# Relation attention of a graph kernel: another way to the one-hot of the target keys, and the weighing of rows on another engine

### What is the reference?

```python
def rel_gat(W, a_s, a_d, b, mask):
    x = (node_inp @ W).reshape(N, H, D)
    es = jnp.einsum('nhd,hd->nh', x, a_s)
    ed = jnp.einsum('nhd,hd->nh', x, a_d)
    logit = jax.nn.leaky_relu(es[src] + ed[dst], NEG_SLOPE)
    logit = jnp.where(mask[:, None], logit, -1e+30)
    mx = jax.ops.segment_max(logit, dst, num_segments=N)
    ...
    p = jnp.exp(logit - mx[dst]) * mask[:, None]
    den = jax.ops.segment_sum(p, dst, num_segments=N)
    alpha = p / jnp.where(den > 0, den, 1.0)[dst]
    msg = alpha[..., None] * x[src]
    out = jax.ops.segment_sum(msg, dst, num_segments=N)
    ...
```

### Which lines change?

`keyT` comes from one VectorE comparison of the spread keys with the partition's number plus one, and no longer from two ScalarE passes. `keyhot` is `keyT` turned back: TensorE multiplies each 128x128 block with the identity into a new PSUM tile, and ScalarE copies the four blocks of a group to SBUF with one instruction. GpSimd makes no comparisons any more; it weighs the rows, which VectorE did. The sums stand one group later in TensorE's loop and the additions one group later in VectorE's. The table of keys with edges on partitions, its transposes in the phase ahead, and the ScalarE copies from it are gone.

```diff
--- before.py
+++ after.py
@@ -320,8 +320,6 @@
         pe.wait_ge(row, 3)
     elif kind == "index":
         pe.wait_ge(S.s_made, INDEX)
-    elif kind == "key":
-        pe.wait_ge(S.s_made, KEY)
     elif kind == "src":
         pe.wait_ge(row, 16 * KC)
     else:
@@ -627,9 +625,6 @@
 
         by_step = lambda t, kc: t[:, :].rearrange("e (s k) -> e k s", k=kc)
         moves = []
-        for k in range(0, KKC, 4):
-            n = min(4, KKC - k)
-            moves.append(("key", [key[:, v, :] for v in range(k, k + n)], by_step(K.key, KKC)[:, k:k + n, :]))
         for k in range(0, KC, 4):
             moves.append(("src", [step[:, v, 0, :] for v in range(k, k + 4)], by_step(K.src, KC)[:, k:k + 4, :]))
         for k in range(0, KC, 4):
@@ -988,10 +983,8 @@
         S2 = 2 * H
         xe = flat(K.outside[:, :, :])[:, 0:RG * U * XW].rearrange("p (b u c) -> p b u c", b=RG, u=U)
         keyrow = ph.sb("keyrow", [P, RG, U * P], BF16)
-        away = ph.sb("away", [P, U * P])
         keyT = ph.sb("keyT", [P, RG, U * P], BF16)
         dv = ph.sb("dv", [P, U, S2])
-        keys = ph.sb("keys", [P, RG, U])
         keyhot = ph.sb("keyhot", [P, RG, U, P])
         logit = ph.sb("logit", [P, U, H])
         leaky = ph.sb("leaky", [P, U, H])
@@ -999,11 +992,12 @@
         p = ph.sb("p", [P, RG, U, H])
         px = ph.sb("px", [P, 2, U, XR])
         dst_ps = [ph.ps(f"dst_ps{b}", [P, U, TERMS * S2]) for b in range(2)]
+        hot_ps = [ph.ps(f"hot_ps{b}", [P, U, P]) for b in range(2)]
         sum_ps = [[ph.ps(f"sum_ps{b}{q}", [P, 2, XR]) for q in range(U // 2)] for b in range(2)]
         s_xe = [ph.sem(f"xe{b}") for b in range(RG)]
         s_kr = [ph.sem(f"kr{b}") for b in range(RG)]
-        s_key, s_kh, s_away, s_kT, s_dst, s_sc, s_arg, s_p, s_px, s_sum, s_acc = (
-            ph.sem(n) for n in ("key", "kh", "away", "kT", "dst", "sc", "arg", "p", "px", "sum", "acc"))
+        s_kh, s_hot, s_kT, s_dst, s_sc, s_arg, s_p, s_px, s_sum, s_acc = (
+            ph.sem(n) for n in ("kh", "hot", "kT", "dst", "sc", "arg", "p", "px", "sum", "acc"))
         block = ph.block()
         key = T.key.rearrange("(j u) e -> j (u e)", u=U)
 
@@ -1021,21 +1015,27 @@
 
         @block.gpsimd
         def _(pool):
-            def keyhots(j, b):
-                if past(j, RG):
-                    pool.wait_ge(s_sum, (j - RG + 1) * U)
-                pool.wait_ge(s_key, j + 1)
+            def weigh(j, b):
+                pool.wait_ge(s_p, j + 1)
+                if past(j, 2):
+                    pool.wait_ge(s_sum, (j - 1) * U)
                 settle(pool, K)
-                for u in range(U):
-                    pool.tensor_scalar(keyhot[:, b, u, :], K.ramp[:, 1:P + 1], keys[:, b, u:u + 1], None,
-                                       ALU.is_equal).then_inc(s_kh, 1)
-
-            pipeline(pool, GROUPS, RG, [(1, keyhots)])
+                pool.tensor_tensor(px[:, b % 2, :, :].rearrange("p u (h s) -> p u h s", h=H),
+                                   xe[:, b, :, 0:XR].rearrange("p u (h s) -> p u h s", h=H),
+                                   p[:, b, :, :].unsqueeze(3).to_broadcast([P, U, H, HW]), ALU.mult).then_inc(s_px, 1)
+
+            pipeline(pool, GROUPS, RG, [(0, weigh)])
 
         @block.vector
         def _(dve):
 
-            windows = Windows(nc, dve, mybir.EngineType.DVE, K.reg_kw, KWINDOWS - 1, U, 2 * RG, 6)
+            windows = Windows(nc, dve, mybir.EngineType.DVE, K.reg_kw, KWINDOWS - 1, U, 2 * RG, 7)
+
+            def spread(j, b):
+                dve.wait_ge(s_kr[b], filled(j, b, RG, 16))
+                if past(j, RG):
+                    dve.wait_ge(s_hot, j - RG + 1)
+                dve.tensor_scalar(keyT[:, b, :], keyrow[:, b, :], K.part1[:, 0:1], None, ALU.is_equal).then_inc(s_kT, 1)
 
             def select(j, b, step):
                 if step == -1:
@@ -1057,14 +1057,6 @@
                         dve.wait_ge(s_p, j - RG + 1)
                     dve.tensor_tensor(arg[:, b, :, :], leaky[:, :, :], dv[:, :, H:S2], ALU.subtract).then_inc(s_arg, 1)
 
-            def weigh(j, b):
-                dve.wait_ge(s_p, j + 1)
-                if past(j, 2):
-                    dve.wait_ge(s_sum, (j - 1) * U)
-                dve.tensor_tensor(px[:, b % 2, :, :].rearrange("p u (h s) -> p u h s", h=H),
-                                  xe[:, b, :, 0:XR].rearrange("p u (h s) -> p u h s", h=H),
-                                  p[:, b, :, :].unsqueeze(3).to_broadcast([P, U, H, HW]), ALU.mult).then_inc(s_px, 1)
-
             def add(j, b, u, w):
                 dve.wait_ge(s_sum, j * U + u // 2 * 2 + 2)
                 if u or past(j, 1):
@@ -1074,17 +1066,17 @@
 
             def tick(t, h, has):
                 slot = lambda skew: (h - skew) % RG
-                if has(6):
-                    w = windows.of(t - 6, (h - 6) % (2 * RG))
+                if has(7):
+                    w = windows.of(t - 7, (h - 7) % (2 * RG))
                 for u in range(U):
-                    if has(6):
-                        add(t - 6, slot(6), u, w[u])
-                    if has(4) and u == 1:
-                        weigh(t - 4, slot(4))
+                    if has(7):
+                        add(t - 7, slot(7), u, w[u])
+                    if has(1) and u == U - 1:
+                        spread(t - 1, slot(1))
                     if has(3):
                         select(t - 3, slot(3), u - 1)
 
-            ticks(dve, GROUPS, 2 * RG, 6, tick)
+            ticks(dve, GROUPS, 2 * RG, 7, tick)
             dve.wait_ge(s_acc, KSTEPS)
 
         @block.scalar
@@ -1095,28 +1087,19 @@
                     act.wait_ge(s_px, j - RG + 1)
                 act.activation(p[:, b, :, :], arg[:, b, :, :], ACT.Exp).then_inc(s_p, 1)
 
-            def keep(j, b):
-                if past(j, RG):
-                    act.wait_ge(s_kh, (j - RG + 1) * U)
-                act.activation(keys[:, b, :], K.key[:, ds(j * U, U)], ACT.Copy).then_inc(s_key, 1)
-
             def load(j, b):
                 if past(j, RG):
-                    act.wait_ge(s_away, j - RG + 1)
+                    act.wait_ge(s_kT, j - RG + 1)
                     settle(act, K)
                 act.dma_start(keyrow[:, b, :], key[ds(j, 1), :].to_broadcast([P, U * P])).then_inc(s_kr[b], 16)
 
-            def spread(j, b):
-                act.wait_ge(s_kr[b], filled(j, b, RG, 16))
-                if past(j, 1):
-                    act.wait_ge(s_kT, j)
-                act.activation(away[:, :], keyrow[:, b, :], ACT.Abs, bias=K.part1[:, 0:1], scale=-1.0).then_inc(s_away, 1)
+            def keep(j, b):
+                act.wait_ge(s_hot, j + 1)
                 if past(j, RG):
-                    act.wait_ge(s_dst, j - RG + 1)
-                act.wait_ge(s_away, j + 1)
-                act.activation(keyT[:, b, :], away[:, :], ACT.Relu, bias=K.ones[:, 0:1], scale=-1.0).then_inc(s_kT, 1)
-
-            pipeline(act, GROUPS, RG, [(5, exponentials), (0, load), (2, spread), (2, keep)])
+                    act.wait_ge(s_sum, (j - RG + 1) * U)
+                act.activation(keyhot[:, b, :, :], hot_ps[b % 2][:, :, :], ACT.Copy).then_inc(s_kh, 1)
+
+            pipeline(act, GROUPS, RG, [(4, keep), (5, exponentials), (0, load)])
 
         @block.tensor
         def _(pe):
@@ -1131,9 +1114,14 @@
                     last = pe.matmul(dst_ps[b % 2][:, u, :], keyT[:, b, u * P:(u + 1) * P],
                                      K.edm[:, ds(w[u], 1), :].rearrange("k a c -> k (a c)"), start=True, stop=True)
                 last.then_inc(s_dst, 1)
+                if past(j, 2):
+                    pe.wait_ge(s_kh, j - 1)
+                for u in range(U):
+                    last = pe.matmul(hot_ps[b % 2][:, u, :], keyT[:, b, u * P:(u + 1) * P], K.identb[:, :], start=True, stop=True)
+                last.then_inc(s_hot, 1)
 
             def sums(j, b):
-                pe.wait_ge(s_kh, (j + 1) * U)
+                pe.wait_ge(s_kh, j + 1)
                 pe.wait_ge(s_px, j + 1)
                 for u in range(U):
                     if past(j, 2):
@@ -1141,7 +1129,7 @@
                     pe.matmul(sum_ps[b % 2][u // 2][:, u % 2, :], keyhot[:, b, u, :], px[:, b % 2, u, :],
                               start=True, stop=True).then_inc(s_sum, 1)
 
-            pipeline(pe, GROUPS, RG, [(2, expand), (4, sums)])
+            pipeline(pe, GROUPS, RG, [(2, expand), (5, sums)])
 
 
 def node_update(nc, K, T, acc):
@@ -1967,7 +1955,6 @@
         K.setup = Links(None, ph.sem("setup"))
         constants(nc, K)
         with Phase(nc, "l0") as l0:
-            K.key = l0.sb("key", [P, P * KKC])
             K.last, K.has = l0.sb("last", [P, TILES], I32), l0.sb("has", [P, TILES])
             K.ed, K.valid = l0.sb("ed", [P, TILES, R * H]), l0.sb("valid", [P, TILES, R])
             K.index, K.outside = l0.sb("index", [P, NB], I32), l0.sb("outside", [P, NB, R])
```

### What did one profiled run look like?

One profiled execution on the slowest core, in us unless ns is written; L12 is line 12 of the kernel. 1 busy time (PEld: TensorE's weight loads), 2 busy tenths in 40 slices (PEclk: granted clock), 3 DMA queues, 4 the chain that ended last, 5 costly groups with the idle time before them and its releaser, 6 DMA issues. The chain is left out here.

```text
span 5184.9 us, 102451 instructions
## 1 busy us (share of the span) xinstructions
PE 3324.3 (64%) x16624; PEld 2270.6 (44%) x16625; DVE 3776.1 (73%) x11391; ACT 1411.9 (27%) x2938; POOL 3803.8 (73%) x3678
## 2 busy tenths in 40 slices
PE   5322222222367676557888887778777788787868
PEld 2111111111356565534555554455554555555547
DVE  7686555556688888877877777777777777777764
ACT  3100000001566665532222222222222222222221
POOL 3677777777799998005887888888878878888870
PEclk9655555555677877778999999999999999999999
DMA  6566666664466665337888888888888888888875
GB/s 187 174 194 193 195 193 193 194 195 132 98 155 155 154 155 148 133 118 198 184 179 182 180 177 180 177 182 178 179 177 177 183 178 180 177 180 181 181 148 156
DMA packets 714037, 891.75 MB, mean 172 GB/s; under 512 B 112381, under 2 KB 544481, under 8 KB 713726
## 3 DMA queue, kind: packets, MB, share of 16 engines
q0 software_dynamic: 217200, 396.10, 37.2%
q1 hardware_dynamic: 439758, 392.80, 26.4%
q10 hardware_dynamic: 56976, 101.87, 6.4%
HBM read 652.30 MB, written 238.06 MB: 172 GB/s over the span
## 5 line engine op out<-in xcount | busy, mean ns | idle before, releaser
L1635 POOL DMA_INDIRECT sums<-msg_bsum,k_sidx x831 | 1321.8, 1591 | 286.2 <-issue 241.3
L1737 ACT ACTIVATE msg_low_ps<-msg_xs 128x512 f32<-128x512 f32 x928 | 558.0, 601 | 1985.6 <-DVE msg_xs L1706 1966.3
L1772 PEld LDWEIGHTS msg_both_ps<-msg_onehot,msg_hid 128*128 128x128 f32 x3712 | 552.1, 206 | 1217.7 <-DVE msg_bsum L1679 686.1
L1649 POOL DMA_INDIRECT msg_ga<-ab,k_bsrc x832 | 826.3, 993 | 347.1 <-issue 196.9
L1785 PE MATMUL msg_pre_ps<-msg_rw,msg_lt 128*128 128x512 f32 x1856 | 1029.3, 638 | 8.9 <-DMA msg_rw<-ab 8.9
L685 POOL DMA_INDIRECT max_xe<-rows,l_index x832 | 807.7, 971 | 261.5 <-issue 253.3
L1772 PE MATMUL msg_both_ps<-msg_onehot,msg_hid 128*128 128x64 f32 x3712 | 616.1, 292 | 514.5 <-DVE msg_bsum L1679 502.4
L1030 POOL TENSOR_SCALAR att_keyhot<-k_ramp,att_keys 128x128 f32<-128x128 f32 x1028 | 702.4, 701 | 28.7 <-ACT att_keys L1101 28.7
L1716 DVE TENSOR_TENSOR msg_hid<-msg_xs,msg_low_ps 128x512 f32<-128x512 f32 x928 | 635.0, 684 | 90.4 <-ACT msg_low_ps L1737 73.0
L1774 PE MATMUL msg_both_ps<-msg_hid,msg_same 128*128 128x256 f32 x1856 | 653.4, 436 | 0.0
L1705 DVE TENSOR_TENSOR msg_xs<-msg_pre_ps,msg_ga 128x256 f32<-128x256 f32 x928 | 389.1, 419 | 361.4 <-issue 138.2
(11 more groups left out here) (300 smaller groups left out, 5238.8 us busy)
## 6 DMA issues: line engine op xcount, KB each, us to landing
msg_rw<-ab SPq DMA_DIRECT2D x928, 128.0 KB
l_outside<-xe SPq DMA_DIRECT2D x1028, 72.0 KB, 2.6
xe<-max_xe SPq DMA_DIRECT2D x104, 576.0 KB, 3.1
max_src<-srcs ACTq DMA_DIRECT2D x104, 512.0 KB, 3.9
att_keyrow<-key ACTq DMA_DIRECT2D x257, 128.0 KB, 3.4
msg_lt<-in_efT SPq DMA_DIRECT2D x928, 32.0 KB
rows<-node_rows SPq DMA_DIRECT2D x50, 288.0 KB
max_begin<-begin ACTq DMA_DIRECT2D x104, 128.0 KB, 2.5
```

The lines of the kernel that those rows point to most:

```text
L1635: pool.indirect_dma_start(T.sums[k % 2], bass.IndirectOffsetOnAxis(ap=K.sidx[:, k:k + 1], axis=0), bsum[:, (k + 1) % SB, :], None, compute ...
L1649: pool.indirect_dma_start(ga[:, (k + 1) % RB, :], None, T.ab, bass.IndirectOffsetOnAxis(ap=K.bsrc[:, k:k + 1], axis=0)).then_inc(s_ga[k % ...
L1737: act.activation(low_ps[u % 2][:, :], xs[:, u % 2, :], ACT.Copy, scale=SLOPE1).then_inc(s_low, 1)
L1772: pe.matmul(fwd_ps[u % 2][:, q * WIN:(q + 1) * WIN], hid[:, b % 2, u, HID + q * P:HID + (q + 1) * P], onehot[:, b, u, :], start=True, stop ...
```

### How long did it take before?

| | us |
|---|---|
| time, median of 3 runs (range) | 5197.43 (5194.04 to 5199.47) |
| span of the profiled execution | 5184.9 |
| relation attention, first to last comparison of GpSimd | 1352.7 to 2058.1 |
| busy on GpSimd, whole span | 3803.8 (73%) |
| busy on VectorE, whole span | 3776.1 (73%) |
| busy on ScalarE, whole span | 1411.9 (27%) |
| busy on TensorE, whole span | 3324.3 (64%) |

### Did it help?

The kernel needs nearly the same time, 0.45% more.

The changed kernel takes 5220.9 us (5217.4 to 5222.7, four runs) against 5197.3 us before: a ratio of 1.0045, 95% interval 1.0031 to 1.0059. It is slower by 23.6 us.

A forecast was written before the change was run, and what follows sets the result against it. SyncE's own work, about 2.70 us a group, was taken as the bound; winning its 13.7 us of waiting, plus about 2 us for transposes less some 2 for drain, gave 5197 - 14 = 5183 us, within 5165 to 5225.

The forecast's parts named there:

- SyncE's issuing sets a floor of about 2.70 us a group: Relation-attention stage: SyncE's register loads, addresses and four DMA issues take about 2.70 us a group; only 13.7 us waiting winnable.
- The change relieves GpSimd: Relation-attention stage: one 544-element multiplication replaces four comparisons on GpSimd, an estimated 1.6 us, perhaps 1.9, against 2.74 a group.
- The change relieves VectorE, which gives away 0.73 us and takes at most 0.4: Relation-attention stage: per group VectorE loses 0.73 us of weighing and gains a 512-element bf16 comparison, at most about 0.4 us.
- the stretch to 1.9 us: Relation-attention stage: GpSimd's multiplication, an estimated 1.6 us, would lengthen to perhaps 1.9 us beside VectorE.
- The way to the other side: GpSimd's multiplication costs 3.0 us for 544 elements, adding 0.2 us a group, ending near 5255 us; slower overall given 0.18.
- ScalarE's copy at 0.6 us and TensorE's extra 0.4 to 0.8 us stay off the path: Relation-attention stage: ScalarE's copy replaces two 0.72 us passes; TensorE, busy about 1.9 us, gains four products; both beside SyncE's pace.
- 2 us from the key transposes against 2 us of drain: Outside the stage's steady pace: removed key transposes save about 2 us; one more stage of drain costs some 2 us.

### Why was the prediction wrong?

The main cause: the weighing that moved to GpSimd holds VectorE. GpSimd's multiplication of 544 elements takes 1.11 us, and a VectorE instruction with two SBUF inputs, or the bf16 comparison of the keys, that starts within it ends only after it. With the weighing put back on VectorE, so that GpSimd does nothing, the leaky step takes 182 ns, the logit 183, the comparison 346 and the argument 183; in the changed kernel their means between 1400 and 2000 us are 518, 366, 415 and 197 ns: 0.60 us a group is held. Not all of it lands; which part hides in waits and overlaps was not tried. What lands is 2.84 us a group less VectorE's own 2.43 (its pace with 16 of 136 columns weighed and one row load of four left out), 0.41 us. That carried VectorE from below SyncE's 2.71 us to above it, and above the 2.75 of before: 0.088 us for 256 groups, 22.5 of the 23.6 us measured. With the weighing cut to 16 columns, and GpSimd kept as long at work by a fill that only writes, the kernel took 0.2% less than before; with the full weighing it took 0.45% more.

This agrees with the Trainium skill: the page "SBUF — State Buffer", section "Who interferes with whom", says that a VectorE instruction with two SBUF inputs contends with a GpSimd instruction that reads SBUF, and not with one that only writes it, and that a VectorE instruction in a two-port mode contends with GpSimd. The traces agree: the logit reached 1090 ns beside the multiplication and 0.19 us at most where it began within the fill, and the key comparison 957 ns beside the fill. In which mode the comparison ran, no run shows. On the same page of the Trainium skill, the section "SBUF: two separate sides" says that whoever starts first keeps the shared ports for the whole instruction. That fits the multiplication with two inputs (held for up to 0.9 of its 1.11 us) and not the one with one input, the rows times a constant (0.5 of 1.57 us); here the measurement decides.

Point by point:

- **SyncE's issuing sets a floor of about 2.70 us a group, so little can be won.** Right. With only 16 of 136 columns weighed, and so hardly any holds, the stage ran at 2.710 us, SyncE waited for nothing and VectorE waited 57.8 us for rows; one load less a group took the pace to 2.432. That kernel gained 0.21%, close to the forecast of 0.27%. It leaves 120 of 136 columns unweighed, so it is no better version of the change.
- **The change relieves GpSimd.** Right in direction, and over-sized in cost: 1.12 us instead of 1.6 to 1.9. After the change GpSimd's busy time did not set the pace; the length of its one instruction did, through VectorE.
- **The change relieves VectorE, which gives away 0.73 us and takes at most 0.4.** This is the step that failed. The comparison costs 0.35 us by itself, as said; the price that was missed is the 0.60 us a group in which the work given away stops the work that stayed, of which 0.41 us landed. The sum put that at nothing and looked for contention only on GpSimd's side (the stretch to 1.9 us).
- **Why the trace of before did not warn.** GpSimd was busy 99% of that stage with comparisons of one SBUF tensor, and VectorE's leaky step stayed at 179 ns. There GpSimd's own instructions were the ones with long records (0.60 us in the median, 0.70 in the mean, 1.17 at most). One sign stood there all the same: VectorE's logit took 234 ns in the mean and up to 360, against 183 and at most 193 with GpSimd silent. The multiplication by a constant shows that a long GpSimd instruction with one input holds VectorE for part of its length only; why, these runs do not tell.
- **The way to the other side.** Slower was given 0.18, by a GpSimd so slow per element that it would pass 2.76 us. The outcome came to that side by another way: GpSimd was faster than thought, and idle for 450 of 700 us. That 5220.9 us still lies between the stated 5165 and 5225 is luck: no term of the sum stands for the holds that brought it there.
- **ScalarE's copy at 0.6 us and TensorE's extra 0.4 to 0.8 us stay off the path.** Right: 0.597 us for the copy, 0.38 to 0.60 us for four products in the timeline, and VectorE waited 2 us in all for TensorE.
- **2 us from the key transposes against 2 us of drain.** Neither is seen by itself: the stage's first reduction starts between 1349.6 and 1356.7 us in the kernels without the transposes and at 1353.2 in the one with them.

### What carries over to other kernels?

Before work moves from VectorE to GpSimd, list the VectorE instructions that will run beside it: those with two SBUF inputs, and here a bf16 comparison, can be held for nearly as long as one GpSimd instruction with two inputs lasts, and the price falls on whichever engine sets the pace. If the move is wanted all the same, several short GpSimd instructions hold less than one long one: four pieces took 1.0011 of the old time where one took 1.0045. And look for the slowest queue first: here SyncE's own issue work left 0.2% to win, whatever the other engines saved.

### What did the runs show of the hardware that was not expected?

- A GpSimd multiplication of 544 fp32 elements takes 1.57 us with one SBUF input and a constant, and 1.11 us with two SBUF inputs; yet the faster one holds VectorE longer (up to 0.9 us against 0.5).
- A GpSimd fill, which reads nothing, held a bf16 VectorE comparison for up to 0.6 us, and no fp32 instruction with two inputs that began within it (192 of them, 0.19 us at most).
- Taking all of GpSimd's code out of one stage went with a message phase, which begins some 330 us after it, that was 90 us longer, and with 323 instead of 47 packets in the instruction queue during that phase. The cause was not tried.
